# Feed-forward weights loaded by SyncE behind the value rows, and a new order of turns on every engine of a two-layer transformer kernel

## The chip, the cores and the metric

The kernel runs on the 8 cores of one Trainium2 chip, two dies of four cores. Each core works on its own 4 of the 32 sequences, and no core waits for another. The metric is the device time of the slowest core in microseconds (us). A core has five engines with a program of its own each: TensorE (PE: matmuls and transposes; PEld is its weight load), VectorE (DVE), ScalarE (ACT), GpSimd (POOL) and SyncE (SP, which only issues DMAs here). ScalarE issues DMAs too.

## The reference, cut to what matters

x is 32 sequences of 256 tokens of 256 numbers, the context 32 times 77 tokens. All weights differ by layer.

```python
x = x + xattn(layernorm(x), ctx)          # layer 0, 16 heads of 16
x = x + ffn(layernorm(x))                 # layer 0
x = x + xattn(layernorm(x), ctx)          # layer 1
x = x + moe(layernorm(x))                 # layer 1

def xattn(q_in, kv):                      # softmax(q k^T / 4) v, then Wo
    q, k, v = q_in @ Wq.T + bq, kv @ Wk.T + bk, kv @ Wv.T + bv
    ...
def ffn(x):                               # 256 -> 1024 -> 256
    h = bit_linear(x, w1)                 # 8-bit rows times ternary weights
    h = silu(depthwise_conv1d(h))         # 3 taps along the sequence
    return bit_linear(h, w2)
def act_quant(x):
    scale = 127.0 / clip(max(abs(x), axis=-1), 1e-05)
    return clip(round(x * scale), -128, 127) / scale
def weight_quant(w):
    scale = 1.0 / clip(mean(abs(w)), 1e-05)
    return clip(round(w * scale), -1, 1) / scale
def moe(x):                               # 16 experts of width 128, and a shared one
    s = sigmoid(x @ gate_w.T) + gate_bias # best 2 of 4 groups, best 4 experts in them
    ...                                   # y = sum of comb[t, e] * expert_e(x[t]), + shared(x)
```

## The kernel before

**Two streams.** A core's 1024 tokens are two streams of 512 (4 tiles of 128 rows), number 0 and 1. Each stream walks the same list of steps (STEPS): layernorm, keys and values, transposes of x, queries, attention, feed-forward, the second attention, routing, 17 experts (16 and the shared one, number 0), output. Each stream has four PSUM banks, A to D.

**The order is a table.** On each engine both streams' programs are written as generators that stop (yield) at each piece of a step. `merge` takes them in turn by a string of 0 and 1 (TURNS): a 0 lets stream 0 go on to its next stop, a 1 stream 1. Within a stream nothing can change places, between the streams anything can. An engine works strictly in the order of its table. When the piece in front waits on a semaphore, all that stands behind it waits too. So a table has to match the other four.

**Attention of one tile t** (steps `sc`, `pt`, `av`). PE computes the scores of 6, 6 and 4 heads into banks A and B (L593). DVE takes the maximum and subtracts it (L1106, L1112). ACT exponentiates in two parts (L786). PE transposes the probabilities in three parts of 4, 4 and 2 blocks through bank C (L606), ACT reads each part out (L769), and PE multiplies by the values in bank D (L620). DVE divides by the sums (L1120, L1123). Steps `oT` and `wo` transpose the result (L634) and multiply it by Wo (L646), and DVE adds the residual and takes the statistics of the next layernorm (L1135, L954 to L965). POOL raises the variance to -1/2 (L1288), and ACT scales the rows (L838).

**Value rows.** DVE writes v_keys (L1095). SP stores it to scratch in HBM in the order in which the blocks need it (L412), waits for that and loads it back (L417, L418), layer by layer and stream by stream (`value_rows`). POOL spreads it into `vals` (L1331).

**Feed-forward.** Its weights come raw, in 4 pieces of 512 KB, into the space that later holds the raw experts (`raw_ff`). In layer 0's attention DVE sums their magnitudes (step ternary, L992), PE adds over the partitions (L555), POOL and DVE make them ternary (L1298, L1005, L1304). DVE quantizes the rows of x (L1145 to L1164), PE transposes them (`xsT`) and computes 8 slices m of the hidden layer (`ffh`, L674). ACT applies the middle and one outer tap (L795, L802), DVE the others (L973, L977), ACT the silu (L809). PE transposes the slice (L684) and DVE takes its largest magnitude (L984). When all 8 are done, DVE forms the scale (L1185 to L1195), PE spreads it (`sbc`, L659), DVE scales (L1204) and rounds (L1215) the 8 slices, and PE multiplies by w2 (L697) slice by slice as they come.

**Experts.** SP loads expert n (L404), ACT and DVE split its weights into a high and a low part (step split: L899, L1239). PE computes h1 and h3 (L733), ACT the silu of h1 (L919). POOL multiplies by the routing weight (L1359), which comes as rows through HBM (steps `cT`, comb_chunk). DVE multiplies with h3 (L1263). ACT and POOL split the product (L928, L1365), and PE multiplies by w2 of the expert (L747).

**ScalarE's tables.** Exp and Tanh share one set of tables here, Silu has another. When the next function lies in the other set, an ACT_TABLE_LOAD goes ahead of it.

## Time and profile before

| | before |
|---|---|
| median of 3 runs | 368.82 us (368.63 to 382.79) |
| profiled execution: span of the slowest core | 366.4 us (all cores 364.3 to 366.4) |
| what lies around the span, against the median | 2.4 us |
| PE busy | 332.2 us, 91% |
| DVE busy | 226.4 us, 62% |
| ACT busy | 177.7 us, 48% |
| POOL busy | 165.8 us, 45% |

The span runs from the first to the last instruction. The profile shows no time of that execution beside its span, so the span is what a sum is made against. Busy time says how full an engine is over all stages. Which engine holds the others up has to be read stage by stage, from waits: a row of the timeline gives the start, the length, the engine, the line and the tile, and in square brackets the idle time before it and what ended it.

### The profile page before, as it was taken

The numbers are of one execution on the slowest core, as the hardware profiler recorded it, in microseconds if no ns is written. First come the engines' busy times: TensorE is split into PE (matmuls) and PEld (weight loads), VectorE is DVE, ScalarE is ACT, GpSimd is POOL, SyncE is SP. The second block draws the span as 40 slices with busy tenths as digits, with TensorE's granted clock in tenths as the row PEclk, the third lists the DMA queues.
The fourth block names the chain that finished last, engine by engine and source line by source line (L and its number), as shares of the span: only waits on it lengthen the run. The fifth ranks groups of instructions, "written<-read, shape, count | busy, mean of one in ns | idle before, by whom it ended". The sixth has DMA issues, their size and how long they took to land.

```text
span 366.4 us, 5288 instructions; the slowest of 8 cores (364.3 to 366.4 us)
## 1 busy us (share of the span) xinstructions
PE 332.2 (91%) x1924; PEld 269.7 (74%) x1924; DVE 226.4 (62%) x493; ACT 177.7 (48%) x304; POOL 165.8 (45%) x130
## 2 busy tenths in 40 slices
PE   0899999998678577999999989999999999999996
PEld 0745888987455364566888866888988988889885
DVE  1507988577998996984977675446245434444333
ACT  1363456264877423375575654544345354443540
POOL 0388029811356236014000112567596568396781
PEclk9999999999999876999999999999999999999999
DMA  7997100011281000000014103342547774438203
GB/s 134 217 213 148 28 3 0 2 17 19 25 224 46 2 0 0 2 10 36 0 43 131 43 2 117 56 151 102 185 149 178 136 216 137 111 97 176 70 0 116
DMA packets 33445, 30.60 MB, mean 83 GB/s; under 512 B 22354, under 2 KB 25452, under 8 KB 33420
## 3 DMA queue, kind: packets, MB, share of 16 engines
q1 hardware_dynamic: 31620, 27.32, 30.0%
q10 hardware_dynamic: 1800, 2.94, 3.3%
q8 instruction: 16, 0.26, 0.3%
q14 instruction: 9, 0.07, 0.1%
HBM read 28.51 MB, written 1.74 MB: 83 GB/s over the span
## 4 chain that ended last, share of the span: by engine, by line
PE 55%; DVE 9%; ACT 4%; issue 1%; POOL 1%; POOLq 0%; DVEq 0%; ACTq 0%
PE bank_A L733 13%; PE bank_B L733 12%; PE bank_C L747 7%; PE bank_D L747 6%; PE bank_D L620 4%; PE bank_C L606 2%; DVE arena L1204 2%; PE bank_A L593 2%; PE bank_B L593 2%; PE bank_B L646 1%; ACT xn L838 1%; DVE am_block L984 1%; DVE arena L1215 1%; PE bank_A L697 1%; PE bank_B L674 1%; DVE arena L977 1%
## 5 line engine op out<-in xcount | busy, mean ns | idle before, releaser
L1239 DVE TENSOR_TENSOR w_lo<-raw_w,w_hi 128x768 fp32r<-128x768 f32 x34 | 40.9, 1213 | 33.6 <-ACT w_hi L899 33.6
L1359 POOL TENSOR_TENSOR arena<-arena 128x512 f32<-128x512 f32 x32 | 46.1, 1449 | 28.1 <-ACT arena L919 18.9
L1365 POOL TENSOR_TENSOR u_lo<-arena,u_hi 128x512 fp32r<-128x512 f32 x34 | 45.8, 1349 | 24.9 <-ACT u_hi L928 24.9
L928 ACT ACTIVATE u_hi<-arena 128x512 fp32r<-128x512 f32 x34 | 21.3, 631 | 65.5 <-DVE arena L1263 59.0
L1288 POOL TENSOR_TENSOR rstd<-var_eps,neg_half 128x4 f32<-128x4 f32 x8 | 8.1, 1018 | 96.0 <-DVE var_eps L965 96.0
L1263 DVE TENSOR_TENSOR arena<-arena,bank_B 128x512 f32<-128x512 f32 x34 | 23.0, 685 | 44.8 <-POOL arena L1359 42.6
L769 ACT ACTIVATE arena<-bank_C 128x512 f32<-128x512 f32 (+2 forms) x50 | 25.8, 525 | 40.3 <-PE bank_C L606 35.9
L620 PEld LDWEIGHTS bank_D<-vals,arena 128*128 128x128 f32 (+1 forms) x320 | 39.0, 192 | 2.1 <-issue 1.7
L620 PE MATMUL bank_D<-vals,arena 128*128 128x51 f32 (+3 forms) x320 | 39.1, 269 | 0.0
L899 ACT ACTIVATE w_hi<-raw_w 128x768 fp32r<-128x768 f32 x34 | 27.9, 834 | 0.5 <-PE bank_D L747 0.5
L733 PE MATMUL bank_A<-xmT_hi,w_hi 128*128 128x512 f32 x68 | 27.1, 399 | 0.3 <-ACT arena L919 0.3
L733 PE MATMUL bank_A<-xmT_hi,w_lo 128*128 128x512 f32 x68 | 26.7, 393 | 0.0
L733 PE MATMUL bank_B<-xmT_hi,w_hi 128*128 128x512 f32 x68 | 26.5, 390 | 0.0
L733 PE MATMUL bank_A<-xmT_lo,w_hi 128*128 128x512 f32 x68 | 26.5, 390 | 0.0
L733 PE MATMUL bank_B<-xmT_hi,w_lo 128*128 128x512 f32 x68 | 26.5, 389 | 0.0
L733 PE MATMUL bank_B<-xmT_lo,w_hi 128*128 128x512 f32 x68 | 26.5, 389 | 0.0
L606 PEld LDWEIGHTS bank_C<-ident,arena 128*128 128x128 f32 (+1 forms) x160 | 19.0, 141 | 9.9 <-ACT arena L769 3.0
L606 PE MATMUL bank_C<-ident,arena 128*128 128x128 f32 (+1 forms) x160 | 25.0, 277 | 0.4 <-ACT arena L786 0.3
L786 ACT ACTIVATE arena<-arena 128x924 f32<-128x924 f32 (+1 forms) x32 | 21.5, 710 | 7.3 <-DVE arena L1112 7.3
L919 ACT ACTIVATE arena<-bank_A 128x512 f32<-128x512 f32 x34 | 19.4, 587 | 9.7 <-PE bank_A L733 9.5
L1106 DVE TENSOR_REDUCE mx<-bank_A 128x6 f32<-128x462 f32 (+1 forms) x24 | 13.7, 574 | 15.8 <-PE bank_A L593 15.6
L593 PE MATMUL bank_B<-arena 128*128 128x308 f32 (+2 forms) x64 | 21.2, 435 | 0.6 <-DVE arena L1112 0.6
(172 smaller groups left out, 824.1 us busy)
## 6 DMA issues: line engine op xcount, KB each, us to landing
raw_w<-in_moe_w SPq DMA_DIRECT2D x34, 384.0 KB, 4.5
arena<-comb_rows SPq DMA_DIRECT2D x16, 512.0 KB, 6.5
raw_w<-in_ff_w ACTq DMA_DIRECT2D x4, 512.0 KB, 7.7
att_w<-in_att_w SPq DMA_DIRECT2D x6, 256.0 KB, 5.6
xin<-in_x SPq DMA_DIRECT2D x4, 256.0 KB, 7.6
out<-xr SPq DMA_DIRECT2D x4, 256.0 KB, 2.5
v_rows_scratch<-v_keys SPq DMA_DIRECT2D x4, 154.0 KB
v_rows<-v_rows_scratch SPq DMA_DIRECT2D x8, 72.0 KB, 3.2
```

The source lines that it names most:

```text
L593: mm = nc.tensor.matmul(bank[b][:, (lo - h0) * CTX:(hi - h0) * CTX], st.qT[:, o, t * P:(t + 1) * P], st.kblk[:, seq, o, lo - 8 * o:hi - 8 ...
L606: mm = nc.tensor.transpose(bank["C"][0:n, j * P:(j + 1) * P], st.prob[:, t % 2, r:r + n], ident[:])
L620: mm = nc.tensor.matmul(bank["D"][:, lo * VW:(hi + 1) * VW], st.probT[0:n, i, :], st.vals[0:n, t // (T // NB), c, 0:hi - lo + 1, :].rearra ...
L733: mm = nc.tensor.matmul(bank[b][:], w[:, k, :], x[:, k, :], start=j == 0, stop=j == 3 * KD - 1)
L747: mm = nc.tensor.matmul(st.yb[t // 2][:, t % 2 * D:(t % 2 + 1) * D], u[:, n % 2, t * P:(t + 1) * P], st.w2(w, n), start=n == 0 and j == 0 ...
L769: return nc.scalar.activation(out, src, func, **kw).then_inc(st.bank_free[b], 1)
L786: nc.scalar.activation(part, part, ACT.Exp, scale=HD ** -0.5).then_inc(st.p_ready, 1)
L899: nc.scalar.activation(st.w_hi[:, n % SPLIT_SLOTS, :], st.raw[:, n % RAW_SLOTS, :], ACT.Copy).then_inc(st.hi_ready, 1)
L1239: nc.vector.tensor_tensor(st.w_lo[:, n % SPLIT_SLOTS, :], st.raw[:, n % RAW_SLOTS, :], st.w_hi[:, n % SPLIT_SLOTS, :].bitcast(F32), ALU.su ...
L1263: nc.vector.tensor_tensor(st.m_t[:, n % 2, :], st.m_silu[:, n % 2, :], bank["B"][:], ALU.mult).then_inc(bank_free["B"], 1)
L1359: nc.gpsimd.tensor_tensor(st.m_silu[:, n % 2, :], st.m_silu[:, n % 2, :], st.comb_b[:, c % 2, j, :], ALU.mult).then_inc(st.u_ready, 1)
L1365: nc.gpsimd.tensor_tensor(st.u_lo[:, n % 2, :], st.m_t[:, n % 2, :], st.u_hi[:, n % 2, :].bitcast(F32), ALU.subtract).then_inc(st.ulo_read ...
```

## The change

`load_ffn` (four pieces of weights and two tables of the convolution, six DMAs) is taken from ScalarE, where it stood behind the first layernorm of stream 0, and given to SyncE, where it stands behind the value rows of layer 0 of the last stream. All five strings of TURNS are replaced; of each only the beginning is shown.

```diff
 TURNS = {
-    "sp": "01010001110011001001100101010010000101010001111011111010011",
+    "sp": "01010001100001110001000001100110111011001100010101111110011",
...
-    "act": "0000111010110010001010111000001110110000100001011111011011000100001000010000001101101111111111111000"
+    "act": "0000011011101010101100001011010000010101010101001111101011000100100000100010000100111111111101001110"
...
@@ sync @@
+            def load_ffn():
+                for i in range(FF_PIECES):
+                    sp.dma_start(raw_ff[i], dram["ff_w1" if i < FF_PIECES // 2 else "ff_w2"][:, ff_columns(i)]).then_inc(ff_in[i], 16)
+                for name, tile in (("conv_w", conv_w), ("conv_b", conv_b)):
+                    sp.dma_start(tile[:], dram[name]).then_inc(conv_in, 16)
+
             def program(st):
                 for s in st.steps:
                     if s[0] == "vals":
                         yield
                         yield from value_rows(st, s[1])
+                        if s[1] == 0 and st is streams[-1]:
+                            load_ffn()
@@ scalar @@
-            def load_ffn():
...
                             nc.scalar.activation(st.xn[:, t, :], src[:, t, :], ACT.Identity, bias=st.shift[:, t:t + 1],
                                                  scale=st.rstd[:, t:t + 1]).then_inc(st.xn_ready, 1)
-                        if s == ("ln", 0) and st is streams[0]:
-                            load_ffn()
```

**SyncE, layer 0.** Names end in the number of their stream. Before:

```order
L412 DMA v_rows_scratch<-v_keys0 77x32x16
L412 DMA v_rows_scratch<-v_keys1 77x32x16
L417 DMA v_rows0<-v_rows_scratch 128x9x16 x2
L418 DMA v_rows0<-v_rows_scratch 80x2x16
L417 DMA v_rows1<-v_rows_scratch 128x9x16 x2
L418 DMA v_rows1<-v_rows_scratch 80x2x16
L462 DMA att_w<-in_att_w 128x512 x4
```

Changed:

```order
L411 DMA v_rows_scratch<-v_keys0 77x32x16
L411 DMA v_rows_scratch<-v_keys1 77x32x16
L416 DMA v_rows0<-v_rows_scratch 128x9x16 x2
L417 DMA v_rows0<-v_rows_scratch 80x2x16
L416 DMA v_rows1<-v_rows_scratch 128x9x16 x2
L417 DMA v_rows1<-v_rows_scratch 80x2x16
L443 DMA raw_w<-in_ff_w1 128x1024 x2
L443 DMA raw_w<-in_ff_w2 128x1024 x2
L445 DMA conv_w<-in_conv_w 128x24
L445 DMA conv_b<-in_conv_b 128x8
L469 DMA att_w<-in_att_w 128x512 x4
```

The six DMAs now stand between the value rows and the weights of layer 1's attention, and behind both waits for the scratch.

**TensorE, where stream 0 leaves the feed-forward.** L684 and, in the change, L691 is the transpose of a hidden slice for its magnitude, L697 or L704 the product with w2, L510 or L517 the transposes of the next layernorm's rows, of which one pair stands here for four. Before:

```order
L684 MATMUL bank_C1<-ident,arena1 128x128 x4
L697 MATMUL bank_A0<-ff_w2,arena0 128x256 x16
L684 MATMUL bank_D1<-ident,arena1 128x128 x4
L697 MATMUL bank_B0<-ff_w2,arena0 128x256 x16
L684 MATMUL bank_C1<-ident,arena1 128x128 x4
L684 MATMUL bank_D1<-ident,arena1 128x128 x4
L510 MATMUL bank_A0<-ident,xn0 128x128
L510 MATMUL bank_B0<-ident,xn0 128x128
```

Changed:

```order
L691 MATMUL bank_D1<-ident,arena1 128x128 x4
L704 MATMUL bank_A0<-ff_w2,arena0 128x256 x16
L704 MATMUL bank_B0<-ff_w2,arena0 128x256 x16
L691 MATMUL bank_C1<-ident,arena1 128x128 x4
L691 MATMUL bank_D1<-ident,arena1 128x128 x4
L691 MATMUL bank_C1<-ident,arena1 128x128 x4
L517 MATMUL bank_A0<-ident,xn0 128x128
L517 MATMUL bank_B0<-ident,xn0 128x128
```

Before, all eight hidden slices of stream 1 stood ahead of stream 0's product with w2. Now five do, and slices 5 and 6 come between that product and the transposes (their matmuls, L681, are left out here), slice 7 behind them.

**ScalarE, where the experts of stream 0 begin.** L918 is the silu of h1, L787 the exponential, L776 reads of PSUM, L927 the high part of the product. Before, one table load stands there:

```order
L838 ACTIVATE xn1<-xr1,shift1,rstd1 128x256 x4
L919 ACT_TABLE_LOAD
L919 ACTIVATE arena0<-bank_A0 128x512
L904 ACTIVATE xmT_hi1_57<-bank_A1 128x512
L904 ACTIVATE xmT_hi1_57<-bank_B1 128x512
L928 ACTIVATE u_hi0_53<-arena0 128x512
L769 ACTIVATE arena0<-bank_D0 16x512
```

Changed:

```order
L918 ACT_TABLE_LOAD
L918 ACTIVATE arena0<-bank_A0 128x512
L776 ACTIVATE arena1<-bank_C1 128x512
L776 ACTIVATE arena1<-bank_C1 128x256
L787 ACT_TABLE_LOAD
L787 ACTIVATE arena1<-arena1 128x924
L787 ACTIVATE arena1<-arena1 128x308
L927 ACTIVATE u_hi0_53<-arena0 128x512
L776 ACTIVATE arena0<-bank_D0 16x512
L898 ACTIVATE w_hi1<-raw_w 128x768
L918 ACT_TABLE_LOAD
L918 ACTIVATE arena0<-bank_A0 128x512
```

Stream 0 starts its experts while stream 1 is still in its last attention tile, and there are six table loads in the whole program instead of four.

## Rows read from the trace of the kernel before

**Rows 1.** Slowest core by stretch: busy us of PE, PEld, DVE, ACT, POOL, PE clock, DMA, GB/s.

```profile
10.00:80.00 70.00, 69.06 (x400) 53.25 (x401) 46.50 (x115) 34.80 (x65) 38.70 (x28) 1.00 0.35 77
80.00:115.00 35.00, 27.45 (x155) 20.93 (x154) 31.04 (x72) 24.66 (x43) 12.54 (x11) 1.00 0.43 86
115.00:160.70 45.70, 35.85 (x188) 25.25 (x187) 41.05 (x97) 18.09 (x29) 14.96 (x14) 0.85 0.00 1
160.70:200.00 39.30, 39.15 (x252) 31.19 (x252) 27.80 (x57) 23.98 (x45) 5.61 (x4) 1.00 0.17 50
200.00:230.00 30.00, 27.85 (x167) 21.68 (x166) 18.92 (x82) 16.73 (x30) 5.03 (x6) 1.00 0.17 51
230.00:350.00 120.00, 120.00 (x688) 105.67 (x687) 53.60 (x58) 54.11 (x87) 81.01 (x58) 1.00 0.51 135
```

**Rows 2.** The same view, the stretch of the lower clock.

```profile
123.50:126.30 2.80, 0.00 (x0) 0.00 (x0) 2.80 (x7) 0.52 (x1) 0.00 (x0) 0.87 0.00 0
126.30:131.60 5.30, 5.27 (x20) 3.63 (x21) 5.02 (x10) 1.57 (x3) 1.45 (x2) 0.50 0.01 3
139.80:143.40 3.60, 3.57 (x16) 3.05 (x17) 0.45 (x1) 2.45 (x5) 3.60 (x4) 0.50 0.00 0
```

**Rows 3.** Timeline of SP: start, length (from first issue to last), line, transfer.

```profile
16.97 6.92 SPq L412 DMA_DIRECT2D v_rows_scratch<-v_keys  x2
26.16 1.14 SPq L417 DMA_DIRECT2D v_rows<-v_rows_scratch  x2
...
28.81 1.00 SPq L417 DMA_DIRECT2D v_rows<-v_rows_scratch  x2
...
79.37 0.32 SPq L412 DMA_DIRECT2D v_rows_scratch<-v_keys  x1
83.49 1.02 SPq L417 DMA_DIRECT2D v_rows<-v_rows_scratch  x2
```

**Rows 4.** DMA issues of the page: KB each, median us to landing.

```profile
raw_w<-in_ff_w ACTq DMA_DIRECT2D x4, 512.0 KB, 7.7
```

**Rows 5.** Timeline of ACT: the read-out of the keys behind the six issues.

```profile
17.05 0.67 ACT L825 ACTIVATE kT<-bank_C,att_bcol 128x154 f32<-128x154 f32 x2 [1.83 <-issue]
```

**Rows 6.** Timeline of DVE and PE, the first scores and weight sums.

```profile
29.34 0.64 DVE L1106 TENSOR_REDUCE mx<-bank_A 128x6 f32<-128x462 f32 x1 [8.56 <-PE bank_A L593]
36.47 1.21 DVE L992 TENSOR_REDUCE wsum<-raw_w 128x1 f32<-128x1024 f32 x1
34.36 1.04 PE L593 MATMUL bank_B<-arena 128*128 128x462 f32 x2 [0.46 <-DVE arena L1112]
```

**Rows 7.** Timeline of PE and DVE, stream 0 enters the feed-forward.

```profile
84.91 0.44 PE L634 MATMUL bank_A<-ident,xn 128*128 128x128 f32 x2 [0.98 <-DVE xn L1123]
79.53 1.21 DVE L1145 TENSOR_REDUCE am<-xn 128x4 f32<-128x1024 f32 x1
```

**Rows 8.** Timeline of DVE and PE, stream 0 leaves the feed-forward.

```profile
124.60 0.42 DVE L1215 TENSOR_SCALAR arena<-arena 128x512 bf16<-128x512 f32 x1
124.93 0.69 DVE L1204 TENSOR_TENSOR arena<-arena,bank_D 128x512 f32<-128x512 f32 x1
128.21 3.64 PE L697 MATMUL bank_A<-ff_w,arena 128*128 128x256 bf16 x16
139.83 0.45 PE L510 MATMUL bank_A<-ident,xn 128*128 128x128 f32 x1 [3.19 <-ACT xn L838]
143.65 1.28 DVE L1204 TENSOR_TENSOR arena<-arena,bank_D 128x512 f32<-128x512 f32 x2 [3.40 <-PE bank_D L659]
161.86 0.60 PE L606 MATMUL bank_C<-ident,arena 128*128 128x128 f32 x4
```

**Rows 9.** Timeline of ACT, a table load and what follows it.

```profile
153.60 1.28 ACT L786 ACT_TABLE_LOAD   x1 [4.56 <-DVE arena L1112]
154.89 1.33 ACT L786 ACTIVATE arena<-arena 128x924 f32<-128x924 f32 x2
```

**Rows 10.** Timeline of POOL, the first routed expert.

```profile
228.40 1.32 POOL L1359 TENSOR_TENSOR arena<-arena 128x512 f32<-128x512 f32 x1 [5.27 <-DMA arena<-comb_rows]
```

More of the change, by code:

```diff
@@ new lines @@
+    "act": "0000011011101010101100001011010000010101010101001111101011000100100000100010000100111111111101001110"
+           "1100000000001011000100100000001101010111110101111010111100101111001000010010001000101101001110011100"
+           "01110111110100011010100110011011010111010100110101110111011111",
+    "dve": "0000111100001001110101000110001000000110001010100100011000001101010101001001001110100100001010110000"
+           "0011110001111110110101000010000010000001000100110000000000000000011010100001111111111111111010001010"
+           "1111111111111110001001101110000000000000001010101010011010001111000011111110111101000110010100100010"
+           "0111011011011110001000111111111101111010011010111011001100011011001101101100110111101110011",
@@ L150 @@
+    "pool": "0101010110000000000010000011010101111000100001000000101011010101101011100011010101010110101110010111"
+           "0101111",
 }
@@ L769, in read_out @@
                 return nc.scalar.activation(out, src, func, **kw).then_inc(st.bank_free[b], 1)
-            def load_ffn():
-                for i in range(FF_PIECES):
-                    act.dma_start(raw_ff[i], dram["ff_w1" if i < FF_PIECES // 2 else "ff_w2"][:, ff_columns(i)]).then_inc(ff_in[i], 16)
-                for name, tile in (("conv_w", conv_w), ("conv_b", conv_b)):
-                    act.dma_start(tile[:], dram[name]).then_inc(conv_in, 16)
             def exponent(st, l, t):
```

17 lines of the change are left out of this document (4 added, 13 removed).

## The prediction

> **What bounds the kernel now.** I read first the busy time by stretch [rows 1]. From 10 to 80 us TensorE is busy 69.06 of 70 us, from 160.7 to 200 39.15 of 39.3, from 230 to 350 all 120. There only its own work counts, and no order shortens that. It loses time in three places. From 80 to 115 us it lacks 35 - 27.45 = 7.6 us and from 115 to 160.7 us 45.7 - 35.85 = 9.9 us, while VectorE is busy 31.04 and 41.05 us: both streams are in the feed-forward, and VectorE is the bound. From 200 to 230 us it lacks 2.2 us, where the experts start.
>
> The second loss is the clock [rows 2]. After 2.80 us without a matmul the granted clock was 0.50 (1.2 of 2.4 GHz) for 5.3 us, and it was 0.50 again from 139.8 to 143.4 us, after the wait of 3.19 us [rows 8].
>
> So the reader is to see: what can be won lies between 80 and 230 us. Up to 160.7 us both orders must do the same work (the places of the tables where both have finished stream 1's second layernorm statistics and stream 0's second score tile agree), and VectorE has 3.96 + 4.65 = 8.6 us free in those two stretches. 8.6 us and a part of the clock is the most that the change could save there, and it needs every wait of VectorE gone.
>
> **The move of the loads.** ScalarE loses six DMA issues, which held up the read-out of the keys by 1.83 us [rows 5]. Worth nothing: TensorE works through stream 1's keys meanwhile and waits for ScalarE nowhere there. If that cover were gone, 1.8 us is the end on that side. SyncE gains the six issues, behind the value rows. In the trace the scratch write, issued at 16.97 us beside 2 MB of feed-forward weights, let the row loads go only at 26.16, 9.2 us later; alone it took 83.49 - 79.37 = 4.1 us [rows 3]. The new order has stream 1's values multiplied behind half of stream 0's queries, which puts its scratch write at about 22.7 us (from 17.0: stream 1's keys 1.2, half the queries 1.9, the values 1.8, VectorE 0.8). Then: 22.7 + 4.1 = 26.8, three row loads at 1.00 us for two [rows 3] make 28.3, and the first 512 KB land 7.7 us behind their issue [rows 4], at 36.0. VectorE sums the first piece at 36.47 now [rows 6], and by the new order at about 37.2. Cost zero, with a cover of only 1.2 us; rival 2 takes it away. Layer 1's weights, issued behind the six, are used a whole attention later: free.
>
> **Start of attention.** Stream 0's first scores come ahead of stream 1's queries, so VectorE starts at about 25.3 instead of 29.34 us [rows 6], and the wait of 0.46 us at 34.36 goes. But ScalarE now exponentiates stream 0's tile before it reads stream 1's second half of the queries. That half is multiplied by 29.8, the exponential needs scores that are subtracted at 29.3 and ends at 30.3, the read-out 0.7 later, at 31.0: TensorE waits 31.0 - 29.8 = 1.2 us. Together **+0.7**, between -0.5 (no such wait) and +1.2.
>
> **Stream 0 enters the feed-forward.** In TensorE's order three pieces of stream 1 (the last scores, a transpose, an attention product: 0.5 + 0.2 + 0.8 us by their neighbours' pitch) now stand ahead of stream 0's last Wo. Its statistics, layernorm and the start of the quantization at 79.53 us [rows 7] come 1.5 us later, and the chain to the transposes has no slack: VectorE waited for its start. TensorE's wait of 0.98 us at 84.91 grows to about 2.5. **+1.5**, between 0 (stream 1's pieces, done early, cover it) and +3 (the longer wait also takes the clock, as the 2.80 us did).
>
> **Stream 0 leaves the feed-forward.** Here lies the gain. VectorE now does stream 0's 8 scalings and 8 roundings in one run: 8 x 0.60 + 8 x 0.33 = 7.5 us (pitches by 124.60 and 124.93 [rows 8]), from about 116.9 to 124.4, with stream 1's convolution behind. Before, the first of these pieces lay among stream 1's, and w2 began at 128.21 [rows 8]. TensorE then has only 2.4 us of other work ahead of the w2 product and waits some 4.5 us, so I count its 32 matmuls at the low clock's pitch, about 3.5/16 = 0.22 us by the 3.64 us of 16. They end at 129.7 (before, the first half alone ended at 131.85), the statistics at 132.0, and the transposes begin at 134.4 instead of 139.83 [rows 8]: 5.4 us earlier. But the work left behind comes back. Stream 1 still lacks convolutions 3 to 7, and its last slices hang one on another: transposes, silu behind stream 0's layernorm on ScalarE, magnitude. I get waits of VectorE of 2.2, 1.4 and 0.9 us there, and stream 1's scale so late that VectorE takes up its scaling at 146.2 us, where it does at 143.65 now. Between the scalings stand stream 0's scores. At the end of the stretch it is where it was (160.6 us), and TensorE reaches stream 0's second probability tile at about 160.4 instead of 161.86 [rows 8]. **-1.4**. The ends: -5.0, if VectorE's wait of 3.40 us at 143.65 and 1.6 us of clock go for good; +2, if the waits above are each half as long again.
>
> **The experts start.** Stream 0 now begins them inside stream 1's last attention. Table loads on ScalarE: Silu, back to Exp, back to Silu, so two more of 1.28 us [rows 9]. Between the two pairs of scores and the probabilities that need them TensorE has 2.0 us of work, against 1.28 + 1.33 + 0.6 = 3.2 us on ScalarE (load, both exponentials [rows 9], the split of one product); the rest, with the head start of stream 1's scores, is a wait of 0.7. The read-out of the routing weights stands behind the same load. Those rows are what POOL waits for even now, 5.27 us [rows 10]; VectorE stands still behind the first routed product, and with it stream 1's last attention tile: 1.0. Small waits at the routing and at stream 1's last layernorm, 1.7. Together 3.4 against 2.2 now [rows 1]: **+1.2**, between -1 and +4.
>
> The Trainium skill, "ScalarE: Activation LUTs", "What ACT_TABLE_LOAD costs", speaks against the change here: a switch costs a load of about 1.28 us and another 1.38 us of drain, 2.66 in all. By that, an estimate from the page, the two switches are 5.3 us of ScalarE instead of 2.6, and the sum would be 2.7 us higher, 373.5. The row agrees with the load and shows no drain: it starts at 153.60 behind an idle engine, and the exponential follows at 154.89. I stay with 2.6.
>
> **The sum.** Against the profiled span: 366.4 + 0.7 + 1.5 - 1.4 + 1.2 = 368.4 us. The median of the runs lies 2.4 us above that span, so **370.8 us**: no difference that counts. (2%, 7.4 us, is about what a measurement here can tell from no change.)
>
> **Rivals.** 1. *The gain stays.* The spread-out waits of VectorE that I read between 135 and 144 us don't come, since the order was laid out so that neither engine meets them. Then the -5.0 holds and the other terms are zero: 363.8 us. For it: 3.40 and 3.19 us at once are lost at one place [rows 8]. Against: those 7.5 us of VectorE's own work don't vanish, and it is the bound. Chance 0.25, of which 0.07 below 361.4.
>
> 2. *The loads come too late; slower.* Place: VectorE's first weight sum, in its order ahead of the second tile's scores. If the second scratch write takes 9.2 us, as beside other traffic [rows 3], instead of 4.1, the first piece lands at 41.1. VectorE, full at that point, stands 3.9 us, TensorE behind it, and such a wait took the clock for 5.3 us [rows 2], another 2.6. It decides from a landing later than 37.2 us on. 368.8 + 2.0 + 3.9 + 2.6 = 377.3 us. Against: the traffic that slowed it is just what moves away. Chance 0.12.
>
> 3. *The orders are worth the same,* and waits only change their names: 368.8 us. Chance 0.18.
>
> **Numbers.** The forecast has 0.45 (367.5 to 374). Faster by over 2% (under 361.4) 0.07, slower by over 2% (over 376.2) 0.12, within 0.81. The range from 363.0 to 376.5 leaves out the far ends of rivals 1 and 2.
>
> **What would show it.** First piece of weights landed before 37 us, and no wait of VectorE at the weight sums (else rival 2). TensorE's wait before stream 0's transposes near 85 us above 2 us. The w2 product of stream 0 at clock 0.50, its transposes near 134 us, and VectorE's waits of 1 to 2 us behind them; if these are missing, rival 1. Three separate table loads near the experts' start, and TensorE idle there for more than 3 us. The prediction is wrong if the stretch up to stream 1's second layernorm is more than 4 us shorter or longer than now, or if the part from 230 us on, full now, gets gaps: I have costed nothing there, where the new order shifts stream 0 ahead by some ten pieces.

## The result

The change is **slower**: 384.35 us in the median of 4 runs (381.9 to 385.03), against 369.17 us for the kernel before beside it; ratio 1.041, 95% interval 1.036 to 1.0459. The forecast was 370.8, with a range of 363.0 to 376.5: wrong in the verdict, no difference that counts, and in the size. The profiled execution took 384.28 us with a span of 382.5. In some executions the cores of a die stand at a lower clock and take some per cent longer; the ratios here leave such executions out (one of the four of the kernel before, at 382.79 us, is one), and so do the places on the median core and the spans that are named for e10 and e11.

The page of the change, parts 1 and 6 (KB each, median us from issue to landing):

```profile
span 382.5 us, 5290 instructions; the slowest of 8 cores (377.8 to 382.5 us)
PE 339.7 (89%) x1924; PEld 272.9 (71%) x1924; DVE 232.2 (61%) x493; ACT 179.5 (47%) x306; POOL 169.9 (44%) x130
...
raw_w<-in_ff_w SPq DMA_DIRECT2D x4, 512.0 KB, 10.1
```

TensorE is idle for 42.8 us instead of 34.2, and busy for 7.5 us more with the same 1924 instructions. About half of that is the clock: what TensorE lost while it was busy at a lower granted clock adds up to 9.4 us on this core, before to 6.1 (on the median core to 8.9 against 4.6). The rest is not taken apart. VectorE is busy for 5.8 us more with the same 493 instructions. That it *works* longer for the same work is the first thing to ask about.

Busy time of the change by stretch, for [rows 1] (its columns):

```profile
10.00:80.00 70.00, 64.51 (x376) 49.67 (x377) 44.38 (x102) 31.98 (x59) 35.97 (x26) 1.00 0.31 70
80.00:115.00 35.00, 27.80 (x160) 21.71 (x159) 29.53 (x70) 25.02 (x44) 11.43 (x11) 1.00 0.29 52
115.00:160.70 45.70, 34.34 (x160) 22.75 (x159) 38.52 (x81) 19.57 (x32) 17.70 (x15) 0.85 0.00 1
160.70:200.00 39.30, 37.65 (x231) 29.50 (x231) 28.94 (x65) 19.89 (x37) 3.54 (x3) 0.96 0.19 61
200.00:230.00 30.00, 28.05 (x180) 22.39 (x178) 18.32 (x59) 19.68 (x33) 7.49 (x5) 1.00 0.21 63
230.00:350.00 120.00, 115.84 (x645) 99.00 (x645) 58.02 (x90) 52.33 (x86) 72.65 (x52) 0.99 0.47 130
```

Two readings. From 230 to 350 us, where TensorE was full, it now lacks 4.2 us, and POOL did 72.65 us of work there instead of 81.01: its work has been put off. And from 200 to 230 us, where I expected more loss, it lacks 1.95 us instead of 2.15. (Of the 1.65 us that it lacks in the row from 160.7 us on, 1.35 lie ahead of 166 us, where the change still is in a part that the kernel before has left by 160.7.)

Stretches of equal length don't hold equal work. So I took from the timelines of TensorE the start of the same piece in each kernel, at places where both orders have done the same work, as the median of the 8 cores (us, and the difference to before):

| place on TensorE | before | change |
|---|---|---|
| A: stream 1's first scores | 28.8 | +1.8 |
| stream 1's last attention product of layer 0 | 81.9 | +1.8 |
| B: stream 0's first hidden slice | 87.2 | +3.6 |
| C: stream 0's last part of the first probability tile, layer 1 | 158.0 | +7.9 |
| stream 0's scores behind it | 163.9 | +8.8 |
| a product h3 of stream 0's experts | 288.9 | +10.9 |
| a product h3 of stream 1's experts | 325.2 | +14.2 |
| end of the last product | 361.7 | +14.4 |

Three parts: front (to B) 3.6, middle (B to C) 4.3, tail 6.5. I had +2.2, -1.4 and +1.2 for them. Of the tail 0.9 us is lost in the 6 us behind C, 2.1 up to 289 us of before, 3.3 from there to 325, and 0.2 behind it.

How far such places can be trusted shows in the kernels below that have the front of the kernel before: at B they stand between -0.4 (e14) and +0.75 us (e12), and most of that is there by 20 us, behind the first matmuls, which wait for DMAs. The length between two places of one kernel is free of it.

### The profile page after: what moved, and what is told of

The parts are those of the page before. It is cut to its first block, busy times and chain, and to the rows that moved or that the text cites. A ratio compares the mean times of both kernels' runs of the same rounds, so it can differ in the third digit from the quotient of the medians.

```text
span 382.5 us, 5290 instructions; the slowest of 8 cores (377.8 to 382.5 us)
## 1 busy us (share of the span) xinstructions
PE 339.7 (89%) x1924; PEld 272.9 (71%) x1924; DVE 232.2 (61%) x493; ACT 179.5 (47%) x306; POOL 169.9 (44%) x130
## 4 chain that ended last, share of the span: by engine, by line
PE 48%; DVE 21%; POOL 9%; ACT 8%; DMA 7%; issue 4%; SPq 2%; ACTq 1%; DVEq 0%; POOLq 0%
PE bank_B L740 7%; PE bank_A L740 7%; PE bank_D L627 6%; POOL arena L1358 4%; PE bank_C L754 4%; PE bank_D L754 4%; POOL u_lo L1364 4%; PE bank_C L613 3%; DVE arena L1203 3%; PE bank_B L600 2%; PE bank_B L653 2%; DMA att_w<-in_att_w 2%; DMA raw_w<-in_ff_w 2%; DVE arena L1214 2%; ACT xn L839 2%
## 5 line engine op out<-in xcount | busy, mean ns | idle before, releaser
L1364 POOL TENSOR_TENSOR u_lo<-arena,u_hi 128x512 fp32r<-128x512 f32 x34 | 46.9, 1386 | 52.0 <-ACT u_hi L927 52.0
L1238 DVE TENSOR_TENSOR w_lo<-raw_w,w_hi 128x768 fp32r<-128x768 f32 x34 | 42.4, 1258 | 33.1 <-ACT w_hi L898 32.9
L1358 POOL TENSOR_TENSOR arena<-arena 128x512 f32<-128x512 f32 x32 | 47.3, 1486 | 23.0 <-ACT arena L918 15.0
L927 ACT ACTIVATE u_hi<-arena 128x512 fp32r<-128x512 f32 x34 | 21.0, 628 | 70.4 <-DVE arena L1262 70.3
L1287 POOL TENSOR_TENSOR rstd<-var_eps,neg_half 128x4 f32<-128x4 f32 x8 | 9.4, 1177 | 85.6 <-DVE var_eps L964 85.6
L776 ACT ACTIVATE arena<-bank_C 128x512 f32<-128x512 f32 (+2 forms) x50 | 25.8, 526 | 39.8 <-PE bank_C L613 39.3
L740 PE MATMUL bank_B<-xmT_hi,w_hi 128*128 128x512 f32 x68 | 27.5, 405 | 0.0
L787 ACT ACTIVATE arena<-arena 128x924 f32<-128x924 f32 (+1 forms) x32 | 22.0, 715 | 11.3 <-DVE arena L1111 11.3
L918 ACT ACTIVATE arena<-bank_A 128x512 f32<-128x512 f32 x34 | 19.6, 588 | 9.5 <-PE bank_A L740 9.3
L600 PE MATMUL bank_A<-arena 128*128 128x308 f32 (+2 forms) x64 | 21.3, 438 | 2.6 <-ACT arena L776 1.7
## 6 DMA issues: line engine op xcount, KB each, us to landing
raw_w<-in_ff_w SPq DMA_DIRECT2D x4, 512.0 KB, 10.1
```

The costliest lines, as they stand in the source:

```text
L600: mm = nc.tensor.matmul(bank[b][:, (lo - h0) * CTX:(hi - h0) * CTX], st.qT[:, o, t * P:(t + 1) * P], st.kblk[:, seq, o, lo - 8 * o:hi - 8 ...
L740: mm = nc.tensor.matmul(bank[b][:], w[:, k, :], x[:, k, :], start=j == 0, stop=j == 3 * KD - 1)
L776: return nc.scalar.activation(out, src, func, **kw).then_inc(st.bank_free[b], 1)
L787: nc.scalar.activation(part, part, ACT.Exp, scale=HD ** -0.5).then_inc(st.p_ready, 1)
L1238: nc.vector.tensor_tensor(st.w_lo[:, n % SPLIT_SLOTS, :], st.raw[:, n % RAW_SLOTS, :], st.w_hi[:, n % SPLIT_SLOTS, :].bitcast(F32), ALU.su ...
L1358: nc.gpsimd.tensor_tensor(st.m_silu[:, n % 2, :], st.m_silu[:, n % 2, :], st.comb_b[:, c % 2, j, :], ALU.mult).then_inc(st.u_ready, 1)
```

## The experiments

The tables of turns can be cut. Take, on all five engines, one order for the steps ahead of a place and the other for the rest; each stream's own sequence stays whole. B is "stream 0 ahead of its first hidden slice, stream 1 ahead of its layer 1 keys", C is "stream 0 ahead of its third score tile of layer 1, stream 1 ahead of the transposes of its second layernorm". Ratios are to the kernel before, run beside each.

### The move and the tables apart

```diff
 e1: SyncE runs load_ffn, all five TURNS as before
-    "pe": "0001010101011001...
+    "pe": "0010110011001100...
 e2: the new TURNS, and ScalarE keeps load_ffn
-                        if s[1] == 0 and st is streams[-1]:
+                        if s == ("ln", 0) and st is streams[0]:
                             load_ffn()
```

> The loads of the feed-forward weights on SyncE as in the change, all five tables as before. Theory A (the tables are the cause; the move is free): within 1 us of the kernel before, 368 to 370 us, since in the old order both scratch writes are issued at 17 us and without 2 MB beside them end near 21 us, so the first piece lands near 32 us, ahead of its use at 36.5 us. Rival B (the move is the cause of the front part): the first piece lands after 36.5 us, VectorE waits 1 to 4 us at the first weight sum, and the kernel takes 371 to 374 us.

Measured: 367.9 us against 368.06, ratio 1.0003 (0.9991 to 1.0015).

> The five new tables, with the loads on ScalarE as before. Theory A: the loss is all in the tables, so 382 to 386 us as the change. Rival B: the late landing of the weights (VectorE waited 1.6 us for them, and TensorE lost the time behind it) is part of it, and this kernel takes 379 to 382 us.

Measured: 384.9 us, ratio 1.0463 (1.0422 to 1.0504). Theory A holds: the move of the loads costs and brings nothing at the end, the tables cost it all. (On the way it does something: in e2, where ScalarE still issues the loads, TensorE waits 1.2 to 1.7 us for ScalarE near 18 us on four of the eight cores, and in the change on none. At B 0.2 us stands between them, the other way round.) In the change itself the weights were late on one core. The timelines of SP and DVE on the slowest core:

```profile
23.08 2.75 SPq L416 DMA_DIRECT2D v_rows<-v_rows_scratch  x2
...
30.65 3.35 SPq L443 DMA_DIRECT2D raw_w<-in_ff_w  x4
...
39.25 1.22 DVE L991 TENSOR_REDUCE wsum<-raw_w 128x1 f32<-128x1024 f32 x1 [1.59 <-DMA raw_w<-in_ff_w]
```

The other seven cores began that sum between 36.1 and 37.8 us and did not wait for a DMA. The issue at 30.65 us is late by the row loads: SyncE did not wait for the scratch at all, but issuing the six row loads took it from 23.08 to 30.61 us.

### Front, middle and tail by themselves

```diff
 e3 (loads on SyncE)
-old order throughout
+new order up to B, old order behind it
 e4 (loads on ScalarE)
-old order throughout
+old order up to C, new order behind it
 e5 (loads on ScalarE)
-old order throughout
+old order up to B, new order from B to C, old order behind it
 e8 (loads on SyncE)
-new order throughout
+new order up to C, old order behind it
```

> Loads on SyncE. New order up to the first hidden slice of stream 0 (and stream 1's last Wo of layer 0), old order behind it. In the traces that place is reached 4.1 us later by the change. Theory A (losses add, part by part): 373 us, 4 us over the kernel before. Rival C (what the front loses is given back, since VectorE's waits behind it take it up; the loss lies in later parts): within 1 us of 369.

> Loads on ScalarE. Old order up to stream 0's third score tile of the second attention (both streams through the feed-forward), new order behind it. From that place to the end the change took 7.6 us longer (8.3 us late there, 15.9 at the end). Theory A (losses add): 376 to 377.5 us. Rival C (the tail of the change lost time only because it was entered late and with stream 1 behind, at a clock that had fallen): 369 to 372 us.

> Loads on ScalarE. Old order, but the new one between the entry into the feed-forward and stream 0's third score tile of the second attention. In the traces the change lost 4.2 us there (4.1 late at its start, 8.3 at its end). Theory A (each part of the order loses on its own): 372.3 us, 4.2 over the kernel before; by the runs so far (16.3 in all, less 4.1 for the front and 10.5 for the tail) at least 1.7 over it, 369.8. Rival C (the middle loses only because it was entered late): within 1 us of 368.1.

> Loads on SyncE. New order up to stream 0's third score tile of the second attention, old order behind it: the change with its tail undone. Theory A: 384.4 less 7.6 to 10.5 us, so 374 to 377. Rival C (the late entry into the tail costs what the tail seems to cost): 381 us or more.

| | ratio (95%) | median core at C | at the end |
|---|---|---|---|
| e3, front only | 1.0115 (1.0089 to 1.014) | +3.4 | +3.2 |
| e5, middle only | 1.0147 (1.0068 to 1.0226) | +4.6 | +5.9 |
| e8, front and middle | 1.0256 (1.0204 to 1.0309) | +8.6 | +10.0 |
| e4, tail only | 1.0282 (1.0263 to 1.0302) | +0.5 | +9.7 |

By the limit of 2% e4 and e8 are slower, e3 is the same and e5 unclear; all four intervals lie above 1. Each part loses on its own, and what the front loses (3.3 us at B) is not given back behind it: rival C is out. But the parts don't add up exactly: front and middle alone give 10.0 at the end where the change has 7.9 at C, since the seam at C has a price of its own (1.3 us in e5, 1.4 in e8), and e4's tail costs 9.2 us where the change's costs 6.5. The places show where those 2.7 us lie: in the 6 us right behind C e4 loses 2.6 us, the change 0.9, so 1.7 us of them belong to the seam; behind that e4 loses 6.7 and the change 5.7. So the parts say where to look, and the places in the change itself say how much.

### The middle: two engines that hold each other up

Why did VectorE need 10.1 us (121.5 to 131.6) for 8 scalings and 8 roundings that I had put at 7.5? The timelines of DVE and POOL in the change:

```profile
122.69 1.26 DVE L1214 TENSOR_SCALAR arena<-arena 128x512 bf16<-128x512 f32 x1
...
124.47 0.90 DVE L1214 TENSOR_SCALAR arena<-arena 128x512 bf16<-128x512 f32 x1
...
125.88 0.89 DVE L1214 TENSOR_SCALAR arena<-arena 128x512 bf16<-128x512 f32 x1
...
130.02 0.41 DVE L1214 TENSOR_SCALAR arena<-arena 128x512 bf16<-128x512 f32 x1
```

```profile
121.27 2.40 POOL L1318 TENSOR_TENSOR arena<-kT,headmask 128x616 f32<-128x616 f32 x2
123.62 2.87 POOL L1330 TENSOR_TENSOR vals<-v_rows,rowmask 128x640 f32<-128x640 f32 x2
126.46 2.76 POOL L1318 TENSOR_TENSOR arena<-kT,headmask 128x616 f32<-128x616 f32 x2
```

The first row of DVE's says 1.26 us for a rounding that took 0.42 [rows 8]. No bracket: the profile books the hold-up as work, not as a wait. On this core five of the eight roundings take 0.84 to 1.26 us, on the other seven cores six (0.83 to 1.03). As soon as POOL's six products end, at 129.2 us, a rounding takes 0.41 again. TensorE's timeline shows who pays: the product with w2 goes slice by slice behind the roundings, and its clock falls.

```profile
125.42 0.28 PE L704 MATMUL bank_A<-ff_w,arena 128*128 128x256 bf16 x1 [1.04 <-DVE arena L1214]
126.83 0.28 PE L704 MATMUL bank_A<-ff_w,arena 128*128 128x256 bf16 x1 [1.13 <-DVE arena L1214]
...
131.42 2.44 PE L704 MATMUL bank_A<-ff_w,arena 128*128 128x256 bf16 x10 [0.54 <-DVE arena L1214]
```

PE's share and granted clock in stretches of 2 us (busy, clock, DMA share, GB/s): little work from 124 us on, and half the clock (1.2 of 2.4 GHz) from 130 to 136.

```profile
124.00:126.00 2.00, 0.66 (x4) 1.00 0.04 8
126.00:128.00 2.00, 0.28 (x1) 1.00 0.00 0
128.00:130.00 2.00, 0.68 (x2) 0.81 0.00 0
130.00:132.00 2.00, 0.98 (x4) 0.50 0.00 0
132.00:134.00 2.00, 2.00 (x11) 0.50 0.00 0
134.00:136.00 2.00, 2.00 (x12) 0.50 0.00 0
```

The test keeps POOL off while VectorE rounds (the expectation's "seven" roundings are the five or six above):

```diff
                             pool.wait_ge(st.conv_ready, KH // 2)
+                            if st.g == 0:
+                                pool.wait_ge(st.q2_ready, KH)
```

> The change, with POOL made to wait, ahead of its key products of stream 0 for layer 1, until VectorE has done the 8 roundings of stream 0. In the change seven of these roundings ran beside POOL's products and took 0.84 to 1.26 us, the others 0.41. Theory D (the two engines hold each other up at such operations, and this is the part of the mis-sized run of scalings and roundings): all 8 roundings at 0.41 us, VectorE's run of 16 operations 2.7 us shorter, stream 0's product with w2 done 2.7 us earlier, and the kernel 1 to 3 us faster than the change, 381.5 to 383.5. Rival E (the roundings are long for another reason, such as TensorE reading the same rows): they stay at 0.8 us and more, and the time at 384.4.

Measured: 383.15 us, ratio 1.0365 (1.0327 to 1.0403). DVE and POOL in its trace:

```profile
121.67 0.42 DVE L1214 TENSOR_SCALAR arena<-arena 128x512 bf16<-128x512 f32 x1
...
122.60 0.42 DVE L1214 TENSOR_SCALAR arena<-arena 128x512 bf16<-128x512 f32 x1
...
128.25 2.40 POOL L1320 TENSOR_TENSOR arena<-kT,headmask 128x616 f32<-128x616 f32 x2 [7.03 <-DVE arena L1214]
130.60 2.50 POOL L1332 TENSOR_TENSOR vals<-v_rows,rowmask 128x640 f32<-128x640 f32 x2
```

All 8 roundings are at 0.42 or 0.43 us on all 8 cores, POOL's products fell from 2.87 to 2.50 us for a pair, and stream 0's second group of products with w2 starts 2.2 us earlier on the median core. VectorE's run of 16 operations takes 7.6 us on the median core instead of 10.4. Theory D holds, E is out. Only 1.4 us of it is left at C and 1.0 at the end, though, and the interval of e6's ratio overlaps that of the change (1.036 to 1.0459): the gain is read from the places.

The same cure on the middle alone:

```diff
 e10: e5, and
+                            if st.g == 0:
+                                pool.wait_ge(st.q2_ready, KH)
```

> The kernel with the new middle only, and POOL held back until VectorE has done stream 0's 8 roundings. The new middle alone took 1.0147 times the kernel before. Theory D (its cost is the two engines holding each other up): nearly all of it goes, ratio 1.000 to 1.005. Rival H (it is the order of TensorE itself, stream 1's pieces left behind stream 0's product with w2): ratio 1.010 or more. Below 0.995 it would beat both kernels.

Measured: ratio 1.0159 (1.0067 to 1.0251). Five cores of its trace give +2.6 us at C and +4.3 at the end, against +4.6 and +5.9 in e5. (At B, with the same front as before, these kernels stood at +0.7 and +0.5.) So holding POOL back is worth 2.2 of the middle's 4.1 us at C (1.8 at the end), and about 2 us are the order itself, as rival H says: my expectation of "nearly all" was too high. The ratios of e5 and e10 can't tell the two apart; this rests on the places of five cores.

### The front: the swap on ScalarE

```diff
 ACT, e3 with
+read-out of the queries' second half, stream 1
 exponential of stream 0's first tile
-read-out of the queries' second half, stream 1
```

> The kernel with the new front only (loads on SyncE), and ScalarE reads out stream 1's second half of the queries ahead of stream 0's first exponential, as the old order does. Theory A (the wait of 1.5 us behind that half is the front's first cost): the wait gone, 1 to 1.5 us off 372.1, so 370.6 to 371.1. Rival G (the wait turns into one for the exponential, a few pieces later, since VectorE or ScalarE is the bound there): 372 us.

Measured: ratio 1.0104 (1.0019 to 1.019), where e3 had 1.0115; too wide to decide. On the median core stream 1's first scores stand at +0.7 instead of +1.8, B at +2.5 instead of +3.3, the end at +2.7 instead of +3.2. But e9 is ahead of e3 by 0.6 us already near 22 us, ahead of anything that the swap touches, so of the 1.1 us at the first scores about half is the swap. TensorE's timelines, e3 and then e9:

```profile
31.32 1.56 PE L600 MATMUL bank_A<-arena 128*128 128x462 f32 x4 [1.33 <-ACT arena L776]
```

```profile
29.70 1.56 PE L600 MATMUL bank_A<-arena 128*128 128x462 f32 x4 [0.78 <-ACT arena L776]
47.46 1.01 PE L600 MATMUL bank_A<-arena 128*128 128x462 f32 x2 [0.60 <-DVE arena L1111]
```

On all eight cores the wait falls from 1.33 to 0.78 us: less than half of it goes, and on two of the eight as much turns up again at 47 us, behind VectorE. Theory A had the place right and the gain twice too big.

### The tail: one swap, the table loads, the last third

The largest loss of the tail stands at 329 us. PE and DVE in the change:

```profile
329.45 0.50 PE L740 MATMUL bank_A<-xmT_hi,w_hi 128*128 128x512 f32 x1 [2.03 <-DVE w_lo L1238]
```

```profile
325.54 3.86 DVE L1238 TENSOR_TENSOR w_lo<-raw_w,w_hi 128x768 fp32r<-128x768 f32 x2 [2.69 <-ACT w_hi L898]
```

Two low parts in 3.86 us, where one takes 0.95 alone; and the first of them is for an expert that TensorE needs 10 us later.

```diff
 DVE, e7: the change with
+low part of expert 10, stream 1
 low part of expert 14, stream 0
-low part of expert 10, stream 1
```

> The change with one pair of VectorE's turns in the tail swapped back: it forms the low part of stream 1's expert 10, which TensorE waits for, ahead of stream 0's expert 14, which it needs 10 us later. Theory F (that swap is what opened TensorE's wait of 2.0 us near 329 us and the low clock behind it): the wait gone or under 0.4 us, no stretch of low clock at 330 us, and 3 to 4 us off, 380.5 to 381.5. Rival G (the wait only moves to the next piece, as ScalarE's high part and POOL are as late): the time stays within 1 us of 384.4.

Measured: 384.65 us, ratio 1.0415 (1.0367 to 1.0464), no gain. The waits of PE in its trace behind 300 us (total, times, longest):

```profile
PE bank_C L754 <- POOL u_lo L1364: 2.1, 1, 2.1
```

The wait for VectorE is gone on all eight cores, and one of 2.1 us for POOL stands on all eight two pieces later. Rival G: the wait only moved.

```diff
 ACT, e11: e4 with
+read-outs and both exponentials of stream 1's last tile
 ACT_TABLE_LOAD, silu of stream 0's expert 0
-read-outs and both exponentials of stream 1's last tile, behind an ACT_TABLE_LOAD
-ACT_TABLE_LOAD
```

> The kernel with the new tail only, and ScalarE's first silu of stream 0's experts put behind stream 1's last exponentials, so that the functions switch once, not three times. Theory B (two more table loads of 1.28 us open TensorE's waits of 0.97 and 0.7 us there): both waits gone, 1.5 to 2 us off 378.6, so 376.6 to 377. Rival G (stream 0's first expert comes 3 us later and TensorE waits at its product instead): 378.6 us or more.

Measured: no ratio that could be compared; in its trace four cores have spans of 374.1 to 375.6 us, where e4 had 372.7 to 376.4. From C to the end it is 213.0 us on these four and 213.0 on the median core of e4. Two loads fewer, and nothing gained. PE in e4, and then in e11:

```profile
215.15 0.66 PE L605 MATMUL bank_C<-ident,arena 128*128 128x128 f32 x4 [0.97 <-ACT arena L785]
219.28 1.13 PE L645 MATMUL bank_B<-att_w,arena 128*128 128x256 f32 x4 [0.70 <-ACT arena L768]
```

```profile
214.52 0.47 PE L732 MATMUL bank_A<-xmT_hi,w_hi 128*128 128x512 f32 x1 [1.11 <-ACT arena L918]
217.98 1.13 PE L645 MATMUL bank_B<-att_w,arena 128*128 128x256 f32 x4 [0.49 <-ACT arena L768]
```

The wait has moved from the exponential to the silu that now stands behind it.

```diff
 e12 (loads on ScalarE)
-old order throughout
+old order up to stream 0's product h3 of expert 10 and stream 1's expert 7, new order behind it
```

> Old order up to stream 0's tenth expert, new order behind it. Theory A (the last third of the order has a cost of its own, the wait of 2 us and the low clock behind it): 2.5 to 4 us over the kernel before, ratio 1.007 to 1.011. Rival I (that wait comes from work that the new order has put off before that place, most of all POOL's): ratio 1.000 to 1.003.

Measured: 370.33 us, ratio 1.0034 (1.0014 to 1.0054). The same turns that cost 2.03 us of waiting at 329 us in the change:

```profile
316.31 0.50 PE L732 MATMUL bank_A<-xmT_hi,w_hi 128*128 128x512 f32 x1 [0.85 <-DVE w_lo L1238]
```

and the clock stays at 1.00. The ratio lies between what theory A and rival I gave. By the places e12 loses 1.5 us from 289 us to the end, where the change loses 3.5: somewhat more than half of that loss is brought along from earlier in the order, the rest is the last third's own.

### The tail: what it hangs on

```diff
 e13: the change; e14: the kernel before
-nc.gpsimd.tensor_tensor(st.m_silu[:, n % 2, :], st.m_silu[:, n % 2, :], st.comb_b[:, c % 2, j, :], ALU.mult)
+nc.gpsimd.tensor_tensor(st.m_silu[:, n % 2, :256], st.m_silu[:, n % 2, :256], st.comb_b[:, c % 2, j, :256], ALU.mult)
```

> The change, with POOL's product of the experts (32 instructions of 128x512) cut to half its columns; it leaves out the other half of that product. It tells what the waits of the tail hang on. Theory J (in the new tail TensorE waits for POOL, whose work is put off behind 300 us, and for VectorE where POOL holds it up): the waits near 271 and 329 us and the low clock behind them go, 4 to 6 us off 384.4, so 378.5 to 380.5. Rival K (the waits come from the order of ScalarE and VectorE themselves): 383 us or more.

> The kernel before, with the same half of POOL's product left out: what POOL costs the old order. Theory J: TensorE waits for POOL nowhere behind 230 us there, so within 0.7 us of the kernel before. Rival K gives the same for this one; if it falls by 2 us or more, POOL bounds both orders and e13 says nothing of the new one.

Both leave out the second half of POOL's product, so they serve for timing alone. Measured: e13 377.86 us, ratio to the kernel before beside it 1.0271 (1.0256 to 1.0286), where the change had 1.041; on the median core it ends 5.3 us ahead of the change. e14 367.87 us against 367.99, ratio 0.9991 (0.9978 to 1.0004). The waits of PE from 230 us on, in the change and then in e13:

```profile
PE bank_A L740 <- DVE w_lo L1238: 2.0, 1, 2.0
PE bank_C L754 <- POOL u_lo L1364: 1.8, 2, 1.5
PE bank_D L731 <- DVE xin L1059: 0.2, 1, 0.2
```

```profile
PE bank_D L731 <- DVE xin L1059: 0.2, 1, 0.2
```

POOL is busy for 20 us less in e13 (150.2 against 169.9), with no change in the order of any engine. The wait of 2.0 to 2.3 us for VectorE near 329 us, which stands on all eight cores of the change, is gone on all eight. On the median core the tail from C to the end costs 1.8 us over before (+7.3 to +9.1), where the change's costs 6.5, and of the 3.3 us that the change loses between 289 and 325 us nothing is left (0.1). In the old order the same relief is worth nothing. So there TensorE hangs on POOL. In the change's trace the way leads over other engines: VectorE's products wait for POOL's, ScalarE's splits wait for VectorE's (4.10 us, up to 322.88 us), and the two late low parts wait for ScalarE (the 2.69 us above).

```profile
322.16 0.69 DVE L1262 TENSOR_TENSOR arena<-arena,bank_B 128x512 f32<-128x512 f32 x1 [0.56 <-POOL arena L1358]
```

Theory J holds for the last third. The wait near 271 us is another matter. The slowest core of e13, shown above, has none, but five of its eight cores still wait 0.5 to 1.0 us for POOL there (in the change five of eight, 0.85 to 1.5 us). The timelines of POOL and PE in the change say why:

```profile
268.27 1.28 POOL L1358 TENSOR_TENSOR arena<-arena 128x512 f32<-128x512 f32 x1 [5.52 <-DMA arena<-comb_rows]
270.83 0.39 PE L754 MATMUL bank_C<-w_hi,u_hi 128*128 128x256 f32 x1 [1.54 <-POOL u_lo L1364]
```

POOL stands for 5.52 us (3.7 to 5.5 over the cores) until the rows of stream 1's routing weights have landed, and the subtraction that TensorE needs stands behind that product. This wait hangs on a DMA and on POOL's order more than on how much POOL has to do; no run here takes POOL's wait for the rows away. In the kernel before POOL waits for the same rows near 237 us (1.6 to 3.8 us), and TensorE doesn't feel it. What the old order does better behind 230 us is in the stretches (230 to 300 us, 300 to 350 us; before, then the change):

```profile
230.00:300.00 70.00, 70.00 (x401) 61.68 (x400) 30.72 (x33) 31.68 (x52) 46.96 (x34) 1.00 0.54 148
300.00:350.00 50.00, 50.00 (x289) 43.98 (x288) 22.88 (x25) 22.43 (x37) 34.05 (x25) 1.00 0.46 116
```

```profile
230.00:300.00 70.00, 67.88 (x380) 57.26 (x380) 33.85 (x66) 31.10 (x52) 39.30 (x29) 1.00 0.46 121
300.00:350.00 50.00, 47.97 (x266) 41.75 (x265) 24.17 (x24) 21.22 (x35) 33.35 (x23) 0.97 0.49 142
```

POOL has 7.7 us less done between 230 and 300 us, as stream 1 starts its experts at 251 us instead of 224 (median core) and TensorE finishes stream 1's attention, which needs no POOL, in the meantime. Part of that is only that the change is 11 us late: at the place at 288.9 us of before, where TensorE has done the same work in both, POOL has 52.3 us of its work left instead of 48.1, so 4.2 us have been put off. Behind it come experts and nothing else, with a POOL product and subtraction of 1.3 to 2.0 us each to 4.2 us of TensorE.

### Is there something faster than both?

VectorE's last operation for stream 1's scale, 4 columns wide, took 1.07 us in the kernel before, beside a product of POOL; alone 0.17. And VectorE then waits 3.40 us [rows 8] for TensorE, which has put stream 0's transposes first.

```diff
 PE, e15: the kernel before with
+spread of stream 1's scale (sbc)
 transposes of stream 0's second layernorm
-spread of stream 1's scale (sbc)
 POOL, e16: e15, and ahead of the key products of stream 1, layer 1
+                            if st.g == 1:
+                                pool.wait_ge(st.sc2_ready, 1)
```

> The kernel before, with two of TensorE's turns swapped: the product that spreads stream 1's scale goes ahead of the transposes of stream 0's second layernorm. In the trace of before the scale is there at 140.25 us and its product starts only at 141.70, and VectorE waits 3.40 us for it. Theory L (VectorE is the bound there): its scalings start 1.4 us earlier and the kernel is 0.5 to 1.4 us faster, ratio 0.996 to 0.999. Rival M (stream 0's transposes, now 2 us later, bring its scores too late, and VectorE stands there instead): ratio 1.000 to 1.004.

> The same swap, and POOL waits with its key products of stream 1 for layer 1 until VectorE has stored stream 1's scale. In the kernel before, that last tiny operation of VectorE (128x4) started at 139.18 us beside such a product and took 1.07 us, where its like took 0.17. Theory D with L: the scale is there at 139.35, TensorE spreads it before stream 0's rows are ready, VectorE starts its scalings 2 to 2.6 us earlier, and the kernel is 1 to 2.5 us faster, ratio 0.993 to 0.997. Rival M: 1.000 or more.

Measured: e15 369.3 us, ratio 1.004 (1.0025 to 1.0054), slower by more than the noise but far under 2%; e16 368.21, ratio 1.0003 (0.9994 to 1.0012), the same. DVE in e16:

```profile
140.11 1.28 DVE L1204 TENSOR_TENSOR arena<-arena,bank_D 128x512 f32<-128x512 f32 x2 [2.17 <-PE bank_D L659]
150.28 0.64 DVE L1106 TENSOR_REDUCE mx<-bank_A 128x6 f32<-128x462 f32 x1 [2.21 <-PE bank_A L593]
```

On the median core the scalings start at 140.3 us, before at 142.1, and VectorE's wait ahead of them is 2.17 us on every core instead of 3.0 to 3.4. On three of the eight cores it gives 2.0 to 2.2 us back near 150 us, waiting for stream 0's scores (rival M; in e15 all eight cores wait there, 0.98 to 3.1 us). POOL's products moved beside two of the next roundings, which took 0.72 and 0.85 us on every core. Nothing here beats the kernel before.

## Why the prediction was wrong, step by step

- **The move of the loads: zero.** Right in the sum (e1). The cover of 1.2 us was as thin as I said: the weights were issued at 30.65 us instead of 28.3 and landed 10.1 instead of 7.7 us later, and the slowest core waited 1.59 us. Rival 2's condition came true on one core of eight, its price of 6.5 us nowhere. Its 9.2 us were a misreading: the row at 16.97 us in [rows 3] holds both stores to scratch (x2, 6.92 us from first issue to last), the row loads stand behind the second, and SyncE waited for the scratch 2.3 us at most:

```profile
SPq L417 <- DMA v_rows_scratch<-v_keys: 2.8, 2, 2.3
```

- **Start of attention: +0.7**, measured +1.8 at stream 1's first scores. The wait was there (1.33 us against my 1.2), but what I counted as gained elsewhere did not come. Swapping ScalarE's turns back takes 0.55 us off the wait (e9).
- **Stream 0 enters the feed-forward: +1.5**, measured +1.8 (from +1.8 to +3.6). TensorE's waits there are 0.74 and 0.96 us on every core, not 2.5. About 0.9 us of the median core's loss comes behind them, from the clock: between 84 and 92 us seven of the eight cores have a stretch of 4 us at a granted clock of 0.57 to 0.78, where the kernel before stands at 1.00 on all. So what I had put at the upper end of this term, that the wait also takes the clock, came true with two waits of under 1 us. The slowest core, whose timelines are shown here, is the one that kept its clock.
- **Stream 0 leaves the feed-forward: -1.4**, measured +4.3. The step that failed most. I took w2 to end at 129.7 us and the transposes to start at 134.4; they started at 141.51 (139.9 on the median core), later than the 139.83 of before (138.5). VectorE's run was entered late, at 121.5 us on the slowest core where I had 116.9, mostly by the terms above. The run itself was mis-sized: 7.5 us from rows at which POOL stood still, 10.1 with POOL beside it, and 7.6 again with POOL held back (e6; 1.4 us of it reaches C). The work left behind came back as I said, and for more. VectorE waits 3.1 us in one piece for a convolution tap, and ScalarE's slices had stopped for 7.52 us (up to 133.17 us); that the one comes from the other was not tested.
- **The experts' start: +1.2**, measured about 0 in waits: TensorE lacks 1.95 us from 200 to 230 us, before 2.15. The three table loads came, with waits of 0.97 and 0.72 us behind them, but as waits in place of others; e11 shows that without the two extra loads the time is the same. The higher price by the Trainium skill, "ScalarE: Activation LUTs", "What ACT_TABLE_LOAD costs" (2.66 us a switch, not 1.28), would have put this term 2.7 us further off. The trace agrees with the load and shows no drain here either, now behind a busy ScalarE: its read-out ends at 217.62 us, the load starts at 217.65, and the exponential at 218.94.
- **From 230 us on: zero**, measured 6.5 us over the whole tail: 3.5 behind 289 us of before, 2.1 between 164 and 289 (of which 1.2 are waits of TensorE that the old order has not, all of them behind 230), and 0.9 right behind C. This is the second step that failed. I named it as what would make the prediction wrong and costed nothing, because TensorE was full there. Full meant only that in the old order POOL kept ahead (e14). The prediction took a stretch in which one engine never waits for a stretch in which the order of the others doesn't matter.

**Rival 1** (the gain stays) is out. **Rival 3** (the orders are worth the same) is out as well: each of the three parts loses on its own. The only rival on the slow side was the wrong mechanism, so the chance of 0.12 stood for a case that did not occur, and the one that did had none.

What stays open: about 2 us of the middle beside the hold-up by POOL, what the seam at C costs and why, the 0.9 us right behind C, and how the two ways on which TensorE depends on POOL in the last third, directly and through VectorE, share the 3.3 us.

## What to carry to other kernels

Ahead of costing a new order, write down for each stretch which engine would be next, and how far ahead it is; a full TensorE says nothing about the slack behind it. When two engines' elementwise work is moved beside each other, don't cost it by rows in which one of them stood idle. And when swapping one pair of turns only moves a wait (e7, e11, e15), stop swapping and shorten the suspected engine's work, in both kernels: e13 and e14 settled in two runs, for the last third, what three swaps had not. Then look at what is left: the wait that stayed in e13 hung on a DMA.

## What the runs showed of the hardware

**VectorE and POOL hold each other up, and it depends on the form of the operation.** From the timelines of all 8 cores, the same instruction with POOL idle and with an elementwise operation of POOL beside it (median us, longest):

| VectorE's operation | alone | beside POOL |
|---|---|---|
| round, 128x512 bf16 from SBUF, L1214 in the change | 0.42 | 0.89 (1.26) |
| scale rows, TENSOR_SCALAR `xn<-xn,dq` in SBUF, change | 0.35 | 0.73 (1.38) |
| low part, TENSOR_TENSOR of two SBUF tiles, 128x768, change | 0.95 | 1.42 (2.06) |
| scale, TENSOR_SCALAR of 128x4, before, L1195 | 0.17 | 1.07 |
| multiply by a PSUM tile, L1203 | 0.68 | 0.67 (0.69) |
| largest magnitude from PSUM, L983 | 0.68 | 0.68 (0.69) |
| convolution tap from PSUM, L976 | 0.74 | 0.75 (0.75) |

In the other direction POOL's product of the experts takes 1.29 us alone, 1.98 beside a low part of VectorE (change, median; longest 2.02), and 1.29 beside VectorE's other operations. VectorE's operations that read one operand from PSUM are not touched and don't touch POOL.

The Trainium skill, "SBUF — State Buffer", "Who interferes with whom", states the rule: VectorE and GpSimd share one pair of SBUF ports, which an instruction holds to its end, and it is wanted by `tensor_scalar` in its two-port modes and by an operation with two inputs in SBUF. The trace agrees, with 0.42 against up to 1.26 us for the first kind and 0.95 against up to 2.06 for the second, and with no change for the reductions and the PSUM forms. That rule, held against POOL's six products beside the 8 roundings, speaks for a run longer than the 7.5 us that I took; it took 10.1.

**Such a hold-up is not a wait in the profile.** It lengthens an instruction without a bracket in the timeline. What shows it is the busy time of the same instruction count: 5.8 us more of VectorE here, 2.5 of it in the roundings and 1.5 in the low parts.

**A price that depends on how it is entered.** The same turns near 320 us cost a wait of 0.85 us at full clock in e12, and 2.03 us with a clock of 0.50 behind it on the slowest core of the change (0.66 from 330 to 332 us, 0.50 from 332 to 334). The wait alone doesn't settle it: all eight cores of the change have it (2.03 to 2.32 us), and the clock fell behind it on four of them.
